# A recommendation tower: a quarter of the field pairs multiplied with the batch on partitions and summed on ScalarE

**Profile.** How to read it: one execution, slowest core, us unless ns; L and a number is a source line. 1 busy time by engine, 2 the same in 40 slices (tenths; PEclk the granted TensorE clock), 3 DMA queues, 4 the chain that set the end, 5 groups by cost and what they waited for, 6 DMA issues and landing times.

```text
span 885.8 us, 11091 instructions
## 1 busy us (share of the span) xinstructions
PE 837.1 (95%) x4544; PEld 300.2 (34%) x4544; DVE 574.6 (65%) x499; ACT 113.9 (13%) x185; POOL 484.3 (55%) x518
## 2 busy tenths in 40 slices
PE   0379999999999999999999999999999999999988
PEld 0123333333333333333333333333333333333323
DVE  0145788787766656788766565788776656678850
ACT  0011001001212001001031012001131011000111
POOL 6777777777777777735777774333777700000000
PEclk9988999999999999999999999999999999999999
DMA  8311311111111111100111110000111100000000
GB/s 330 99 27 28 97 27 28 26 27 28 28 26 27 28 29 26 27 12 20 25 27 27 27 28 19 13 13 13 26 27 27 27 4 1 1 1 1 1 0 1
DMA packets 18466, 27.62 MB, mean 31 GB/s; under 512 B 8864, under 2 KB 9136, under 8 KB 17776
## 3 DMA queue, kind: packets, MB, share of 16 engines
q0 software_dynamic: 16384, 16.81, 9.7%
q1 hardware_dynamic: 1312, 8.53, 2.5%
q10 hardware_dynamic: 720, 1.58, 0.5%
HBM read 26.87 MB, written 0.01 MB: 30 GB/s over the span
## 4 chain that ended last, share of the span: by engine, by line
PE 91%; POOL 6%; issue 2%; DMA 0%; ACT 0%
PE proj L354 48%; PE z_ps L375 25%; PE desk_ps L388 6%; POOL rows L201 6%; PE desk_ps L339 4%; PE proj L362 3%; PE desk_ps L395 3%; PE proj L388 1%; PE proj L355 1%; PE proj L395 0%; DMA rows<-tbl,ids_sb 0%; ACT z_sb L291 0%; PE desk_ps L401 0%; DMA ids_sb<-ids 0%; ACT h_sb L277 0%
## 5 line engine op out<-in xcount | busy, mean ns | idle before, releaser
L324 DVE TENSOR_TENSOR prod<-proj,vT 128x1024 f32<-128x1024 f32 x480 | 555.6, 1216 | 266.8 <-PE proj L355 266.6
L201 POOL DMA_INDIRECT rows<-tbl,ids_sb x512 | 483.6, 945 | 225.0 <-issue 152.1
L354 PE MATMUL proj<-vT,w_sb 64*128 64x512 f32 x960 | 454.7, 611 | 3.6 <-issue 2.2
L355 PE MATMUL proj<-vT,w_sb 64*128 64x512 f32 x960 | 454.8, 611 | 0.0
L354 PEld LDWEIGHTS proj<-vT,w_sb 64*128 64x128 f32 x960 | 169.6, 188 | 274.1 <-issue 139.6
L375 PE MATMUL z_ps<-prod,sel 128*32 128x512 f32 x1984 | 239.6, 601 | 0.0
L355 PEld LDWEIGHTS proj<-vT,w_sb 64*128 64x128 f32 x960 | 169.6, 188 | 0.0
L256 ACT ACTIVATE vT<-desk_ps 128x512 f32<-128x512 f32 x64 | 38.2, 598 | 477.1 <-PE desk_ps L339 477.1
L375 PEld LDWEIGHTS z_ps<-prod,sel 128*32 128x32 f32 x1984 | 52.3, 109 | 139.0 <-issue 90.7
L339 PE MATMUL desk_ps<-ident,rows 128*128 128x128 f32 x256 | 44.0, 297 | 39.2 <-DMA rows<-tbl,ids_sb 39.1
L339 PEld LDWEIGHTS desk_ps<-ident,rows 128*128 128x128 f32 x256 | 28.3, 146 | 88.8 <-issue 88.8
(11 more groups left out here) (22 smaller groups left out, 53.5 us busy)
## 6 DMA issues: line engine op xcount, KB each, us to landing
rows<-tbl,ids_sb POOLq DMA_INDIRECT x512, 2.4
w_sb<-w_twin SPq DMA_DIRECT2D x1, 1920.0 KB, 13.0
w_sb<-w_twin SPq DMA_DIRECT2D x1, 1856.0 KB, 22.1
w_sb<-w_twin SPq DMA_DIRECT2D x1, 1600.0 KB, 16.9
w_sb<-w_twin SPq DMA_DIRECT2D x1, 1344.0 KB, 8.6
w_sb<-w ACTq DMA_DIRECT2D x1, 1024.0 KB
w_sb<-w_twin SPq DMA_DIRECT2D x1, 960.0 KB, 4.8
w_sb<-w ACTq DMA_DIRECT2D x1, 512.0 KB
```

The lines of the kernel that those rows point to most:

```text
L201: pool.indirect_dma_start(rows[:, k % GATHER_RING, blk, half * EMBED:(half + 1) * EMBED], None, tables[field], bass.IndirectOffsetOnAxis(a ...
L324: dve.tensor_tensor(prod[:, U % PROD_RING, :, :], proj[U % PROJ_RING][:, :, :], target, ALU.mult).then_inc(s_prod, 1)
L354: pe.matmul(into[:, 0, :], lhsT=w_sb[0:EMBED, x, :], rhs=vT[0:EMBED, a, :], start=True, stop=True)
L355: pe.matmul(into[:, 1, :], lhsT=w_sb[EMBED:P, x, :], rhs=vT[EMBED:P, a, :], start=True, stop=True).then_inc(s_proj, 1)
```

**Starting point.**

| | before |
|---|---|
| median of 3 runs | 887.62 us (885.94 to 887.77) |
| profiled execution, its own time | 887.6 us |
| its span | 885.8 us |
| TensorE matmul busy | 837.1 us (95%) |
| VectorE busy | 574.6 us (65%), 499 instructions |
| ScalarE busy | 113.9 us (13%), 185 instructions |
| GpSimd busy | 484.3 us (55%) |
| granted TensorE clock | 0.99 |

**Reference program.**

```python
e = jnp.stack([tbl_0[ids[:, 0]], ..., tbl_31[ids[:, 31]]], axis=1)   # 2048 x 32 x 64, float32
p, q = e[:, ids_x, :], e[:, ids_y, :]                                # the 496 pairs i < j
z = jnp.einsum('bpj,bpj->bp', jnp.einsum('bpi,pij->bpj', p, w), q)   # w: 496 x 64 x 64
h = jnp.concatenate([z, dense_ctx], axis=1)                          # 2048 x 512
h = jnp.maximum(h @ W_top1 + b_top1, 0.0)                            # 512 x 512
h = jnp.maximum(h @ W_top2 + b_top2, 0.0)                            # 512 x 256
y = h @ W_top3                                                       # 256 x 1
```

**Modification.** In each tile 32 of the 120 twin units become "cross" units. A cross takes a source twin s and a group of four target twins g, for one block of 128 samples: the transposed rows of s are now the stationary operand and the weights of four target twins (512 columns) the moving one, so that the result has the samples on partitions. VectorE multiplies it with the gathered rows, untransposed, of the four twins. There are eight (s, g) and four blocks, so 32 cross units for each tile, and the remaining 92 column units are as before. Each cross product (128x1024) holds 16 field pairs; ScalarE sums each with an activation of 64 columns whose accumulator is stored in one column of z_x. At the end of a tile four transposes ("flip") and a copy turn z_x into the fourth bank of z_sb. Its ring of products has two buffers, the gathered rows stay in groups of four twins (ring of three groups), and z_sb is now single.

The order inside a tile is changed too: the lowest group of source twins is visited across, cross units are spread evenly among the column units from the point where their target group begins, and a tile's transposes stand close ahead of their first use.

```diff
+CROSS = {2: [15, 14], 1: [15, 14, 13], 0: [11, 10, 9]}
+PER_CROSS = 4 * GROUP
+CROSSES = [(s, g) for g in sorted(CROSS, reverse=True) for s in CROSS[g]]
...
+def tile_units(blocks):
+    start = {g: min(n for n, u in enumerate(COLUMN_UNITS) if u[0] == "twin" and u[1] == GROUP * g)
+             for g in CROSS}
+    queue = [("cross", s, g, blk) for s, g in CROSSES for blk in range(blocks)]
+    out, credit = [], 0.0
+    for n, u in enumerate(COLUMN_UNITS):
+        out.append(u + (None,))
+        if queue and n >= start[queue[0][2]]:
+            credit += len(queue) / max(COLUMNS - VISIT - n, 1)
+            if credit >= 1:
+                out.append(queue.pop(0))
+                credit -= 1
+    return out + queue
...
+GROUP_RING, PROJ_RING, PROD_RING, CROSS_RING = 3, 3, 8, 2
+SUM_LAG = 3
+LEAD = 6
...
-        rows = sb("rows", [P, GATHER_RING, BLOCKS, P])
+        rows = sb("rows", [P, GROUP_RING, BLOCKS, GROUP_COLS])
+        prod_x = sb("prod_x", [P, CROSS_RING, 2 * GROUP_COLS])
+        z_x = sb("z_x", [P, BLOCKS, P])
-        z_sb = sb("z_sb", [P, 2, ZBANKS, TB])
+        z_sb = sb("z_sb", [P, ZBANKS, TB])
...
         @block.scalar
+            def sum_cross(t, u):
+                _, s, g, blk = UNITS[t][u]
+                n = nth(t, u)
+                act.wait_ge(s_prod, UNIT0[t] + u + 1)
+                wait(act, s_flip, t)
+                at = CROSSES.index((s, g)) * PER_CROSS
+                for p in range(PER_CROSS):
+                    x = prod_x[:, n % CROSS_RING, p * EMBED:(p + 1) * EMBED]
+                    last = act.activation(x, x, ACT.Copy, accum_out=z_x[:, blk, at + p:at + p + 1])
+                last.then_inc(s_sum, 1)
+
+            def flip(t):
+                act.wait_ge(s_flip, t + 1)
+                wait(act, s_tower, (t - 1) * MLP + H1 // P)
+                act.activation(z_sb[:, CROSS_BANK, 0:width(t)], desk_ps[:, 0:width(t)], ACT.Copy).then_inc(s_flat, 1)
...
         @block.vector
+            def multiply_cross(t, u):
+                _, s, g, blk = UNITS[t][u]
+                U, n = UNIT0[t] + u, nth(t, u)
+                dve.wait_ge(s_vt, t * TWINS + TWINS - GROUP * g)
+                dve.wait_ge(s_proj, U + 1)
+                wait(dve, s_sum, n - CROSS_RING + 1)
+                target = rows[:, group_slot(t, g), blk:blk + 1, :].to_broadcast([P, 2, GROUP_COLS])
+                dve.tensor_tensor(prod_x[:, n % CROSS_RING, :].rearrange("p (n c) -> p n c", n=2),
+                                  proj[U % PROJ_RING][:, :, :], target, ALU.mult).then_inc(s_prod, 1)
...
         @block.tensor
             def project(t, u):
...
+                at = W_AT[kind, a, m]
                 for n in range(2):
+                    part = slice(n * EMBED, (n + 1) * EMBED)
+                    if kind == "twin":
+                        last = pe.matmul(into[:, n, 0:width(t)], lhsT=w_sb[part, at, :],
+                                         rhs=vT[part, a, 0:width(t)], start=True, stop=True)
+                    else:
+                        last = pe.matmul(into[:, n, :], lhsT=vT[part, a, blk * P:(blk + 1) * P],
+                                         rhs=w_sb[part, at:at + GROUP, :], start=True, stop=True)
                 last.then_inc(s_proj, 1)
...
+            def flip(t):
+                pe.wait_ge(s_sum, CROSS0[t + 1])
+                for blk in range(TILE_BLOCKS[t]):
+                    last = pe.transpose(desk_ps[:, blk * P:(blk + 1) * P], z_x[:, blk, :], ident[:, :])
+                last.then_inc(s_flip, 1)
```

More of the change, by code:

```diff
@@ L9 @@
 P = 128
-TB = 512
-TILES = BATCH // TB
-BLOCKS = TB // P
-TWINS = FIELDS // 2
-LONES = TWINS // 4
+TILE_BLOCKS = [4, 4, 4, 4]
+TILES = len(TILE_BLOCKS)
+BLOCKS = max(TILE_BLOCKS)
+TB = BLOCKS * P
+FIRST_BLOCK = [sum(TILE_BLOCKS[:t]) for t in range(TILES)]
+TWINS = FIELDS // 2
+GROUP = 4
+GROUPS = TWINS // GROUP
+GROUP_COLS = GROUP * P
+CROSS = {2: [15, 14], 1: [15, 14, 13], 0: [11, 10, 9]}
+PER_CROSS = 4 * GROUP
+CROSSES = [(s, g) for g in sorted(CROSS, reverse=True) for s in CROSS[g]]
 def pair_row(i, j):
@@ L18, in pair_row, with column_units, keep @@
     return i * (2 * FIELDS - i - 1) // 2 + j - i - 1
[L21 to L35, removed]
+def column_units():
+    def keep(a, m):
+        return m not in CROSS.get(a // GROUP, []) or m // GROUP == a // GROUP
+    out = []
+    for a in range(TWINS - 1, GROUP - 1, -1):
+        out += [("twin", a, m) for m in range(TWINS - 1, a, -1) if keep(a, m)]
+        if a % GROUP == 0:
+            out.append(("lone", a // GROUP, None))
+    low = range(GROUP - 1, -1, -1)
+    across = [("twin", a, m) for m in range(TWINS - 1, GROUP - 1, -1) for a in low if keep(a, m)]
+    out += across[:8] + [("lone", 0, None)] + across[8:]
+    return out + [("twin", a, m) for m in low for a in low if a < m]
@@ L36 @@
+COLUMN_UNITS = column_units()
+COLUMNS = len(COLUMN_UNITS)
+QUADS = COLUMNS // 2
+VISIT = 4
+VISITS = COLUMNS // VISIT
 SLOTS = 16
 ZBANKS = 4
+CROSS_BANK = ZBANKS - 1
 MLP = H1 // P + H2 // P + 1
[L39 to L49, removed]
@@ L50, with needs @@
-W_GROUP = [[g for g in range(len(W_CUTS) - 1) if W_CUTS[g] <= w_at(a, a + 1)][-1] for a in range(TWINS - 1)]
+def needs(unit):
+    kind, a, m = unit[:3]
+    if kind == "twin":
+        return {a, m}
+    if kind == "lone":
+        return set(range(GROUP * a, GROUP * a + GROUP))
+    return {a}
+def tile_units(blocks):
[11 more added lines that the diff above has]
+    return out + queue
@@ new lines, with nth, unit_of_column, last_use @@
+UNITS = [tile_units(b) for b in TILE_BLOCKS]
+UNIT0 = [sum(len(u) for u in UNITS[:t]) for t in range(TILES + 1)]
+CROSS0 = [sum(len(CROSSES) * b for b in TILE_BLOCKS[:t]) for t in range(TILES + 1)]
+def nth(t, u):
+    cross = UNITS[t][u][0] == "cross"
+    before = sum((x[0] == "cross") == cross for x in UNITS[t][:u])
+    return before + (CROSS0[t] if cross else t * COLUMNS)
+def unit_of_column(t, n):
+    return [u for u, x in enumerate(UNITS[t]) if x[0] != "cross"][n]
+def last_use(t, m):
+    return UNIT0[t] + max(u for u, x in enumerate(UNITS[t]) if m in needs(x))
@@ new lines, in last_cross, with lone_before, turned_for, slot_order @@
+def last_cross(t, g):
+    return UNIT0[t] + max(u for u, x in enumerate(UNITS[t]) if x[0] == "cross" and x[2] == g)
+def lone_before(t, h):
+    if h == GROUPS - 1:
+        t, h = t - 1, -1
+    return UNIT0[t] + UNITS[t].index(("lone", h + 1, None, None)) if t >= 0 else -1
+def turned_for(x):
+    kind, a, g = x[:3]
+    most = max(TWINS - m for m in needs(x))
+    return max(most, TWINS - GROUP * g) if kind == "cross" else most
+def slot_order():
+    at, slots = {}, 0
+    for x in UNITS[0]:
+        if x[0] != "lone" and x[:3] not in at:
+            at[x[:3]] = slots
+            slots += GROUP if x[0] == "cross" else 1
+    return at, slots
@@ L53, in chunk_pairs, with w_group @@
+W_AT, W_SLOTS = slot_order()
+W_CUTS = [0, 6, 22, 44, 74, W_SLOTS]
+def w_group(x):
+    return [g for g in range(len(W_CUTS) - 1)
+            if W_CUTS[g] < W_AT[x[:3]] + (GROUP if x[0] == "cross" else 1)][-1]
 def chunk_pairs(c):
-    kind, a, m = UNIT_LIST[c // 2]
+    kind, a, m = COLUMN_UNITS[c // 2]
     n = c % 2
@@ new lines, in schedule, with place @@
+def schedule():
+    after = {}
+    mid = [(t, unit_of_column(t, n)) for t in range(TILES) for n in range(1, COLUMNS, VISIT)]
+    end = [(t, unit_of_column(t, n)) for t in range(TILES) for n in range(3, COLUMNS, VISIT)]
+    def place(t, u):
+        return UNIT0[t] + u
+    for t in range(1, TILES):
+        limit = None
+        for k in range(TWINS - 1, -1, -1):
+            m = TWINS - 1 - k
+            first = min(u for u, x in enumerate(UNITS[t]) if turned_for(x) > k)
+            latest = place(t, first) - LEAD
+            spots = [s for s in mid if place(*s) <= latest and s not in after and (limit is None or s < limit)]
+            spot = spots[-1]
+            assert place(*spot) >= last_use(t - 1, m), (t, k, spot, last_use(t - 1, m), UNIT0[t])
+            after[spot] = ("T", t, k)
+            limit = spot
+    items = {}
+    for t in range(TILES - 1):
+        spots = [s for s in end if s[0] == t + 1][1:]
+        for n, spot in zip(range(-1, MLP), spots):
+            items[spot] = ("F", t, 0) if n < 0 else ("M", t, n)
@@ L81, in schedule @@
     out = []
-    turn_visit = {k: (PHASE[TWINS - 1 - k] - 6) // VISIT for k in range(EARLY, TWINS)}
-    free = [v for v in range(3, VISITS - EARLY) if v not in turn_visit.values()]
+    waiting = []
+    turned = 0
     for t in range(TILES):
-        for u in range(UNITS):
+        for u, x in enumerate(UNITS[t]):
             if t == 0:
[L87 to L90, removed]
+                for k in range(turned, turned_for(x)):
+                    out.append(("T", 0, k))
+                turned = max(turned, turned_for(x))
+            lone = {h for h in range(GROUPS) if ("T", t, TWINS - 1 - GROUP * h) in out and ("L", t, h) not in out
```

(111 more changed lines are left out.)

165 lines of the change are left out of this document (94 added, 71 removed).

**Outcome.** New time over old: 0.9765, so faster.

The kernel after the change takes 866.46 us (median of 4 runs, 864.6 to 867.76) against 887.5 us before: the ratio is 0.9765, with a 95% interval of 0.9741 to 0.9789. It is faster by some 21 us.

A forecast was written before the change was run, and what follows sets the result against it. TensorE was taken to bound the kernel before, ScalarE's sums to pace it after: 159 us sums, 27 us old work and 44 us without sums make about 230 us a tile against 208, four tiles +88 us, about 970 us, range 865 to 1,060.

The forecast's parts named there:

- TensorE as the bound before: Kernel before: TensorE busy all through a 210 us stretch, with VectorE at 145 us and ScalarE at 29 us.
- 55 us less 3 us of its work saved: TensorE: 256 summing matmuls removed, 64 quads of two passes, 55 us; 16 transposes added, some 3 us.
- the projections keep their 512 columns and VectorE its work: Column and cross units: projections stay at 512 columns and VectorE's multiplications at 1,024, unchanged by the exchange.
- The price of a sum: ScalarE's 2,048 activations of 64 columns: 0.31 us each with the accumulator stored, 5 us for each cross unit.
- half of the 90 ns that a bias operand adds: Accumulator store in each ScalarE sum: no row priced it, so half of a bias operand's 90 ns was taken.
- 3.4 us for two column units and a cross: TensorE's time for two column units and one cross, against ScalarE's 5 us for each cross unit.
- The balance that turned the price into a time: ScalarE per tile: sums 159 us, old work 27 us, some 44 us with nothing to sum; about 230 us against 208.
- 27 us of its other work: ScalarE's old work in each tile, beside the sums: 27 us.
- 44 us without sums: ScalarE per tile: crosses start at column 16, pause between groups and end before the last four, leaving some 44 us.
- 1,060 us for that cost: Whole kernel: about 1,060 us if an accumulating activation of 64 columns took 0.357 us.
- The alternative it named: ScalarE sums follow each other every 0.21 us or less, ScalarE keeps pace, about 840 us; faster was given 0.25.
- 836 us of the prediction for a free ScalarE: Whole kernel: about 836 us if TensorE were still the bound after the change.

**Why the prediction was wrong.**

It forecast 970 us, slower, with a range of 865 to 1,060 us; measured were 866.5 us, 2.35% faster than before. The direction is wrong, and the time lies just inside the lower edge of the range.

**What makes the kernel faster.** The exchange takes 256 summing matmuls, 64 rounds of 0.86 us, from the engine that bounds the kernel, and ScalarE can carry the sums in their place almost free of cost. With no unit exchanged and everything else of the change kept (the new order of work, gathered rows kept in three groups, one buffer of z, other pieces of weights) the kernel takes 903.1 us, with the exchange 866.5 us: 36.6 us are the exchange. A steady tile falls from 209.2 to 196.9 us. With 15 of the 16 sums of each cross unit left out it is 195.5 us: taken off TensorE are 13.7 us a tile, 1.4 us of them come back because ScalarE is the slower one in the late part of a tile, where it was busy for 40.0 of 40 us.

**TensorE as the bound before, and 55 us less 3 us of its work saved: right in kind and size.** That is 13 us a tile, and 13.7 us were measured in a steady one. That the projections keep their 512 columns and VectorE its work held too: VectorE's multiplications take 1,221 ns in cross units and 1,215 ns in the others.

**The price of a sum: this step failed.** The prediction took 0.31 us for an accumulating activation of 64 columns: 267 ns, from copies of 512 columns that started 640 ns apart, and half of the 90 ns that a bias operand adds to a copy's duration. Measured is 0.239 us: the ACTIVATE lasts 0.249 us, but what follows starts 0.145 us after it, and the accumulator's read, 0.196 us long, holds the engine for another 0.095 us. With the accumulator left out the same copies follow each other every 0.146 us, and the kernel takes 859.0 us. Of the two parts of the price, the copy was put at 0.267 us and took 0.146 us, and the accumulator was put at 0.045 us and took 0.095 us: two misses that partly cancel. The prediction put full durations end to end where the engine overlaps them. At 3.8 us for a cross unit in place of 5 us ScalarE is no longer far ahead as the bound but a near rival of TensorE (3.4 us for two column units and a cross, by the prediction) and VectorE (three units at 1.13 us from start to start, 3.4 us).

The Trainium skill, in "ScalarE: Activation LUTs", section "What ACT_TABLE_LOAD costs", gives 186 ns + 0.833 ns a column for an ACTIVATE with immediate scale and bias and an overlap of about 93 ns between ACTIVATEs back to back. An estimate from these figures, for 64 columns, is 239 ns for one and 146 ns from start to start, and the kernel whose activations store no accumulator agrees: 242 ns mean duration and 146 ns apart. (That 239 ns is the duration of one copy; the 0.239 us above is the pace of copy and read.) Copies of 512 columns do not show that overlap: those to v_lone are 627 ns long and 640 ns apart, and the four in a row of the last bank of z_ps are 588 ns long and 600 ns apart (451.2 to 453.0 us). Why was not found; both sets also go from one group of partitions to another, which the 64-column ones do not.

**The balance that turned the price into a time: sound in its dependence.** It counted for a tile ScalarE's sums, 27 us of its other work and 44 us without sums. With 24 sums for each cross unit, 5.7 us, the kernel took 1,068 us, where the prediction had 1,060 us for that cost. (ScalarE was idle for 36 us of a steady tile and not 44, a steady tile took 246 us where the balance gives 254, and the first one more, so the closeness of the totals is partly luck.) The stated totals do not all follow from these terms: they give 976 us for 0.31 us a sum, where 970 was written, 888 us for 0.267 us (905 was written) and 1,071 us for 0.357 us (1,060). With the measured 0.239 us they give 122 + 27 + 44 = 193 us a tile, less than the 195 us left to TensorE (208 less 13): the balance itself, at the right price, says that TensorE stays the bound and the kernel becomes faster, about 836 us. The large miss is thus the price, amplified: from 16 to 24 sums, as if a sum cost 0.358 us in place of 0.239 us, the time rises by 201.6 us, 17 us on the mean for each 0.01 us; from 16 sums down to one it falls by 7 us in all.

**The alternative it named, 840 us at 0.21 us or less, came true in kind**: ScalarE nearly keeps pace. It did so without its condition, as a sum takes 0.239 us, and the kernel stayed 26 us above it. The prediction put the rest of the change at nothing: it spoke only of the exchange and left out that the work is also ordered anew. That costs 15.5 us: 903.1 us against 887.6 us with no unit exchanged. In steady tiles it is 3.1 us each. A cut through a run of projections takes TensorE 0.21 us, and the new order makes it with each of 16 groups of transposes; with the transposes moved back beside the sums a tile fell by 1.5 us, and that the rest has the same cause is argued from the number of cuts and not shown. In the first tile it is 6.7 us. Of these 5.0 us are more waiting of TensorE, most likely for ScalarE's copy after transposes that stand directly ahead of their use, which no run tested; the other suspect, the visit across the lowest group, was put back and changed nothing (903.4 us). Nor does the first tile gain from the exchange as the others do: the copy of its last bank of sums to z_sb starts at 250.8 us, against 251.8 us with no unit exchanged, 1 us earlier and not 13. Half of that is the arrival of gathered rows. TensorE's waits for them between 20 and 250 us (total, times, longest) rose from 18.8 us with no unit exchanged to 24.8 us:

```profile
PE desk_ps L529 <- DMA rows<-tbl,ids_sb: 24.8, 7, 9.0
```

Work taken out of a stretch that waits for data turns into waiting. Another 1.6 us come from ScalarE, as with one sum for each cross unit that copy starts at 249.2 us. The rest was not separated; from 60 to 100 us the mean granted TensorE clock was 0.87 in this execution and 0.96 in the one with no unit exchanged. Added up, 836 us of the prediction for a free ScalarE, 15.5 us for the order, some 12 us that the first tile does not gain and 1.4 us in each of the other tiles come to 868 us, where 866.5 us were measured.

**What to carry to other kernels.**

For a train of short instructions on one engine, price one by the time from start to start, taken from instructions of that same length in a row, not by its duration in the table of groups: here 249 and 196 ns of duration were 239 ns of pace together. Where the forecast has a knee and the price is uncertain by a quarter, find the knee before giving the chances: by the prediction's own terms it lay at an estimated 0.242 us a sum ((195 - 27 - 44) us over 512 sums), below its 0.31 us and just above the measured 0.239 us. And when a diff moves work to another engine and also reorders it, cost the order by itself: here it took back 15.5 of 36.6 us.

**What the runs showed of the hardware.**

- Reading ScalarE's accumulator is an instruction of its own, recorded with 196 ns, that adds 0.095 us to the pace of a 64-column activation (0.239 against 0.146 us).
- TensorE pays for a change between kinds of matmul: the first float32 pass of 512 columns after transposes or summing matmuls holds it for 0.53 us instead of 0.43 us, and so does the last one before them. A change of the stationary operand from weights to transposed rows, with the same 64x128 shape, cost nothing to be seen: in the kernel after, two column units between cross units take 1.72 us (386.27 to 387.99 us), four passes of 0.43 us. Other such pairs take 2.2 us, with one sum for each cross unit too, where TensorE waits for VectorE to free a buffer.
- VectorE's 128x1024 float32 multiplications last 1.22 us in the profile and follow each other every 1.13 us. On VectorE, too, the duration is not the pace.
